# A third context tile loaded two slots ahead, loops written out, logits copied by ScalarE, and an add with its operands in the other order

**Profiler page.** The page is one execution under the profiler, slowest core; times in us unless marked ns, Lnnn a source line. Parts: engine busy times, 40 slices in busy tenths (PEclk is TensorE's granted clock), DMA queues, the critical chain, the costliest instruction groups (busy, mean ns, idle before and its releaser), DMA issues.

```text
span 1920.3 us, 30355 instructions
## 1 busy us (share of the span) xinstructions
PE 1811.7 (94%) x11068; PEld 1570.8 (82%) x11068; DVE 1279.8 (67%) x2890; ACT 1101.8 (57%) x2022; POOL 686.1 (36%) x506
## 2 busy tenths in 40 slices
PE   4988987689999999999999999999999999999997
PEld 3766765578888888888888888888888888888886
DVE  4589888786667665766576657665766576657651
ACT  3567766665556555655555556555655555565542
POOL 0000110235443544354335443534353335333333
PEclk9999997689999999999999999999999999999999
DMA  5256353516554655465546555656555555555544
GB/s 173 88 173 223 131 176 118 151 30 132 100 111 92 121 101 112 90 122 96 116 89 118 102 112 96 117 97 116 94 114 98 115 101 110 98 111 91 96 74 58
DMA packets 177773, 214.36 MB, mean 112 GB/s; under 512 B 20464, under 2 KB 102512, under 8 KB 176608
## 3 DMA queue, kind: packets, MB, share of 16 engines
q0 software_dynamic: 50176, 90.77, 32.1%
q1 hardware_dynamic: 127456, 121.74, 20.2%
HBM read 123.10 MB, written 89.34 MB: 111 GB/s over the span
## 4 chain that ended last, share of the span: by engine, by line
PE 86%; DVE 5%; DMA 3%; ACT 3%; issue 1%; SPq 1%; POOL 0%; POOLq 0%; DVEq 0%; ACTq 0%
PE PS L1004 41%; PE PS L982 34%; PE PS L826 3%; DMA vs<-in_ctx_dram 2%; PE PS L817 2%; PE PS L960 2%; PE PS L765 1%; SPq L457 1%; PE PS L845 1%; PE PS L779 1%; DVE x_lo L1758 1%; DVE stats L1404 1%; ACT one_lo L1180 0%; DVE x_back L1517 0%; DVE h_lo L1765 0%
## 5 line engine op out<-in xcount | busy, mean ns | idle before, releaser
L679 POOL DMA_INDIRECT out_dram<-y_out,rows_now x288 | 482.0, 1674 | 816.1 <-ACT y_out L1319 744.4
L982 PE MATMUL PS<-x_hi,w_hi 128*128 128x270 f32 x1792 | 520.3, 290 | 6.2 <-DVE x_lo L1758 4.3
L982 PE MATMUL PS<-x_lo,w_hi 128*128 128x270 f32 x1792 | 516.8, 288 | 0.0
L982 PE MATMUL PS<-x_hi,w_lo 128*128 128x270 f32 x1792 | 516.5, 288 | 0.0
L1004 PE MATMUL PS<-w_hi,h_hi 128*120 128x512 f32 x1152 | 458.6, 398 | 6.7 <-DVE h_lo L1765 6.7
L1004 PE MATMUL PS<-w_lo,h_hi 128*120 128x512 f32 x1152 | 454.4, 394 | 0.0
L1004 PE MATMUL PS<-w_hi,h_lo 128*120 128x512 f32 x1152 | 453.8, 394 | 0.0
L982 PEld LDWEIGHTS PS<-x_hi,w_hi 128*128 128x128 f32 x1792 | 339.7, 190 | 31.3 <-issue 4.6
L982 PEld LDWEIGHTS PS<-x_lo,w_hi 128*128 128x128 f32 x1792 | 340.4, 190 | 21.1
L982 PEld LDWEIGHTS PS<-x_hi,w_lo 128*128 128x128 f32 x1792 | 339.2, 189 | 0.0
L1004 PEld LDWEIGHTS PS<-w_hi,h_lo 128*120 128x120 f32 x1152 | 209.2, 182 | 58.8
(11 more groups left out here) (194 smaller groups left out, 2281.7 us busy)
## 6 DMA issues: line engine op xcount, KB each, us to landing
w_raw<-in_L_ffn_W_dram SPq DMA_DIRECT2D x128, 256.0 KB, 4.0
w_raw<-in_L_ffn_W_dram SPq DMA_DIRECT2D x64, 512.0 KB, 4.7
x_front<-in_x_dram SPq DMA_DIRECT2D x8, 1024.0 KB, 7.0
vs<-in_ctx_dram SPq DMA_DIRECT2D x32, 256.0 KB, 5.0
maxima<-maxima_rows SPq DMA_DIRECT2D x8, 1024.0 KB, 4.7
x_back<-in_x_dram SPq DMA_DIRECT2D x8, 1024.0 KB, 9.0
out_dram<-x_back SPq DMA_DIRECT2D x8, 1024.0 KB, 7.0
xn_rows<-xn SPq DMA_DIRECT2D x8, 1024.0 KB, 9.6
```

Of the source, the lines that this page charges most:

```text
L679: G.indirect_dma_start(out=out[:, :], out_offset=bass.IndirectOffsetOnAxis(ap=rows_now[0:RT, u % HI:u % HI + 1], axis=0), in_=y_out[0:RT, ...
L982: ins = T.matmul(product_at(k, i), w[:, slot, a, kt * P:(kt + 1) * P], v[:, side, x, kt, :], start=(kt == 0 and n == 0), stop=(kt == 1 and ...
```

**Old kernel.**

| | before |
|---|---|
| median of 3 runs | 1922.05 us (1919.88 to 1924.04) |
| span of the profiled execution | 1920.3 us |
| TensorE busy | 1811.7 us (94%) |
| VectorE busy | 1279.8 us (67%) |
| ScalarE busy | 1101.8 us (57%) |
| GpSimd busy | 686.1 us (36%) |
| context transfers | 32 of 256 KB, median 5.0 us to landing |

**Reference program.**

```
x = x + tanh(g_xattn) * mlstm(layernorm(x), ctx, ctx)      # 4 heads of 128
    ig, fg = gate products of [q, k, v];  log_D = cumsum(log_sigmoid(fg)) differences + ig, causal
    C = (q k^T / sqrt(128)) * exp(log_D - rowmax);  Cn = C / (max(|sum C|, exp(-rowmax)) + 1e-6)
    h = layernorm over each head of (Cn v), times (1 + ln_weight)
x = x + tanh(g_ffn) * moe(layernorm(x))                    # softmax router, top 2 of 8, capacity 1075
    out += p_e * (gelu(xb W1[e] + b1[e]) W2[e] + b2[e])    # hidden size 2048
```

**Change tried.**

- `vs` has three tiles. The context of `ahead`, not of `front`, is loaded in slot b, behind the same wait (outputs of slot b - 1 summed). For batch 0 the load stands in slot -2, right behind the first x tile and ahead of the constants; that of batch 1 stands behind the constants and ahead of the zero stores.
- The loops of all engines are written out, so that every wait has a constant. The increments of `passed` are gone, also those in `row_stats`.
- `copy_logits` moves from VectorE to ScalarE, in a slot between the first copy of `ahead` and the copy of head 3. At the end, that of batch 6 stands between one-hot packs 4 and 5 of ScalarE, that of batch 7 ahead of pack 8.
- In `residual` the add of x has the heads as first operand and x as second.

```diff
+CTX_BUFS = 3
-        vs = [sb(f"vs{p}", [P, ST, NH, VW], F32, a_mem) for p in range(2)]
+        vs = [sb(f"vs{p}", [P, ST, NH, VW], F32, a_mem) for p in range(CTX_BUFS)]
...
             def load_ctx(b):
-                p = b[1] % 2
-                wait_apart(sp, head_summed, at(b, 4, -4))
+                p = b % CTX_BUFS
+                wait_past(sp, head_summed, at(b, 4, 4 - 4 * CTX_BUFS))
                 for t in range(ST):
...
                 when(b, spread_maxima)
                 when(ahead, load_front)
-                when(front, load_ctx)
+                if ahead != 1:
+                    when(ahead, load_ctx)
                 when(last, store_x1)
...
             sp.dma_start(gvec[:, :], ln_w.partition_broadcast(P)).then_inc(const_in, 16)
+            load_ctx(1)
             sp.dma_start(xn_dram[TOK:TOK + P, :], zeros[:, :]).then_inc(xn_stored, 16)
...
-            for b in range(-1, 2):
-                slot((0, b))
-            with sp.Fori(0, (B - 4) // 2) as i:
-                slot((i, 2))
-                slot((i, 3))
-            for b in range(B - 2, B):
-                slot((0, b))
+            for b in range(-1, B):
+                slot(b)
...
+            def copy_logits(b):
+                act.wait_ge(logits_made, START + at(b, 1, 1))
+                A.copy(logits[:, 4 * b:4 * b + ST, :], logit_ps).then_inc(logits_copied, 1)
...
                 when(ahead, copy_front, 0)
+                when(last, copy_logits)
                 when(b, copy_head, 3)
...
-            copy_router(near(LAST_BATCH, -1))
-            lows(4, 7)
+            copy_router(LAST_BATCH - 1)
+            lows(4, 5)
+            copy_logits(LAST_BATCH - 1)
+            lows(5, 7)
...
             copy_router(LAST_BATCH)
+            copy_logits(LAST_BATCH)
             lows(8, 14)
...
                 chain(ins)
-                dve.sem_inc(passed, 1)
                 mv = small[kind][:, 0:2, 0:ST].rearrange("p a t -> p t a")
...
-                    ins = V.tensor_tensor(mine, mine, hs[:, t, :, 0:DH], ALU.add)
+                    ins = V.tensor_tensor(mine, hs[:, t, :, 0:DH], mine, ALU.add)
```

More of the change, by code:

```diff
@@ L211, in build @@
         x_back_in = [sem(f"x_back_in{p}") for p in range(2)]
-        ctx_in_sb = [sem(f"ctx_in_sb{p}") for p in range(2)]
+        ctx_in_sb = [sem(f"ctx_in_sb{p}") for p in range(CTX_BUFS)]
         var_made = [sem(f"var_made{k}") for k in range(3)]
@@ L488, in slot @@
+                sp.dma_start(xn_rows[b], xn[:, :, :]).then_inc(xn_stored, 16)
             def slot(b):
-                ahead, front, back, last = near(b, 2), near(b, 1), near(b, -1), near(b, -2)
+                ahead, front, back, last = b + 2, b + 1, b - 1, b - 2
                 when(b, spread_maxima)
                 when(ahead, load_front)
-                when(front, load_ctx)
+                if ahead != 1:
+                    when(ahead, load_ctx)
                 when(last, store_x1)
@@ L496, in slot @@
                 when(front, store_maxima)
-            slot((0, -2))
+            slot(-2)
             sp.wait_ge(pool_const, 1)
@@ L615, in _ @@
             G.memset(wrouter[:, :, :], 0.0)
-            for p in range(2):
+            for p in range(CTX_BUFS):
                 G.memset(vs[p][:, :, :, DH:VW], 1.0)
@@ L647, in slot @@
                         mask(b, h)
-            for b in range(0, 2):
-                slot((0, b))
-            with pool.Fori(0, (B - 4) // 2) as i:
-                slot((i, 2))
-                slot((i, 3))
-            for b in range(B - 2, B):
-                slot((0, b))
+            for b in range(0, B):
+                slot(b)
             pool.wait_ge(table_made, 1)
@@ L897, in slot @@
             def slot(b):
-                ahead, front, last = near(b, 2), near(b, 1), near(b, -2)
+                ahead, front, last = b + 2, b + 1, b - 2
                 spread = not there(b)
@@ L937, in slot @@
                 when(ahead, turn_front, 2)
-            slot((0, -2))
+            slot(-2)
             pe.wait_ge(consts_ready, 1)
-            for b in range(-1, 2):
-                slot((0, b))
-            with pe.Fori(0, (B - 4) // 2) as i:
-                slot((i, 2))
-                slot((i, 3))
-            for b in range(B - 2, B + 2):
-                slot((0, b))
+            for b in range(-1, B + 2):
+                slot(b)
             tables(6, 12)
@@ L1126, in slot @@
             def slot(b, chain):
-                ahead, front, back, last = near(b, 2), near(b, 1), near(b, -1), near(b, -2)
+                ahead, front, back, last = b + 2, b + 1, b - 1, b - 2
                 when(b, exponentials, 0)
-                if in_slot(b, B - 1):
+                if b == B - 1:
                     lows(0, 2)
@@ L1505, in residual @@
             def residual(b, half, chain):
-                hs = heads[b[1] % 2]
+                hs = heads[b % 2]
                 tiles = range(half * ST // 2, (half + 1) * ST // 2)
-                if not (in_slot(b, B - 1) and half == 0):
+                if not (b == B - 1 and half == 0):
                     dve.wait_ge(heads_normed, at(b, 2, half + 1))
@@ L1628, in slot @@
                 when(back, second_stats, chain)
-                when(last, copy_logits)
                 when(front, gate_tops)
-                if in_slot(b, B - 2):
+                if b == B - 2:
                     slots(0, chain)
@@ L1635, in slot @@
                 when(back, second_norm, chain)
-            slot((0, -2), link)
+            slot(-2, link)
             dve.wait_ge(weights_turned, 1)
@@ L1653, in _ @@
             dve.wait_ge(consts_ready, 1)
-            for b in range(-1, 2):
-                slot((0, b), link)
-            with dve.Fori(0, (B - 4) // 2) as i:
-                chain = Chain(dve, v_chain, i, 2 * V_SLOT)
-                slot((i, 2), chain)
-                slot((i, 3), chain)
-                chain.closed()
-            for b in range(B - 2, B):
-                slot((0, b), link)
+            for b in range(-1, B):
+                slot(b, link)
             head_stats(LAST_BATCH, LAST_STATS)
```

191 lines of the change are left out of this document (81 added, 110 removed).

**Predicted.** VectorE sets the pace in slots 1 to 5, context-load waits (24.3 us on TensorE) bound the start and slot 0. Gains 2.3 + 6.4 + 8.7 + 1.0 + 0.8 + 1.2 + 0.8 + 0 - 1.2 = 20.0 give 1902.0 us, range 1895 to 1911.

**After the run.** New time over old: 0.9945, so faster.

| | before | after |
|---|---|---|
| median, runs of the same chip | 1920.97 us (1917.93 to 1924.04) | 1910.32 us (1910.09 to 1912.27) |
| ratio, 95% interval | | 0.9945 (0.9931 to 0.9959) |
| span of the profiled execution | 1920.3 us | 1908.5 us |
| TensorE's mean granted clock | 0.973 | 0.972 |

The kernel is faster by 0.55% (0.41 to 0.69%), some 10.6 us, and the profiled span is 11.8 us shorter. The forecast was 1902.0 us in a range of 1895 to 1911, with a gain of 20.0. Sign and range hold, the size doesn't: a little more than half of the gain came, and the narrower range of 1898 to 1905, which had a chance of 0.60, is missed.

What follows compares the result with a forecast made beforehand.

Steps and rivals of the forecast that it cites:

- Its own signs of being wrong: Three signs: the second x tile becomes the start's long wait, the seeds stay late, or the adds fall to 690 ns throughout.
- Start: Slots -2 and -1: context 0 loaded before the constants brings VectorE's first gates at 27.7 instead of 30.00, gain 2.3 us.
- SP's queue at the start takes its gain back: Rival: SP's load issues cost up to 1.16 us each, so the start loses 1.2; 16.0 in all, 1906 us, chance 0.13.
- Slot 0: Without TensorE's 7.10 us wait for context 1, head outputs follow ScalarE's exponentials and start earlier: gain 6.4 us.
- Slots 1 to 6: VectorE's seed wait nearly goes in slots 1 to 5 (8.7 us), slot 6 gives 1.0, plus small terms 0.8, 1.2, 0.8.
- the ring through ScalarE stays: Rival: seeds come hardly sooner, slots 1 to 5 give 4 us and slot 6 none; 1908 to 1912 us, chance 0.12.
- Gap after the statistics: VectorE's gap after the statistics falls from 0.15 to 0.04 us without the increment: 1.2 us over about 11 places.
- Logits copy: Moving it off VectorE saves 0.14 us in each of six slots, 0.8 us in all.
- Loops and increments: On VectorE, removed increments give 1.2 us and constant instead of register waits in looped slots 0.8 us; loop jumps 0.
- Order of the add: VectorE's x add with swapped operands gains 0, bounds 0 and 4.5 us; rival that order counts: 1897.5 us, chance 0.06.
- Tail: End of attention: the last logits copy on ScalarE delays its last one-hot packs and the slot table, loss 1.2 us.
- Slower by code fetches: Rival: the longer straight code must be fetched, four stalls (23 us) make the kernel slower, about 1925 us, chance 0.04.

Runs made afterwards that it cites:

- e3: The changed kernel with two context tiles and loads one slot ahead again, its other parts kept: 1921.30 us, ratio 1.0002 to the kernel before.
- e1: The changed kernel with context 1 loaded later, behind the zero stores and the second x tile: 1904.97 us, ratio 0.9907 to the kernel before.
- e2: The changed kernel with SP's start order first x tile, constants, context 0, zero stores, second x tile, context 1: 1905.27 us, ratio 0.9919.
- e8: The kernel before with only its loops written out and the extra semaphore increments gone: 1922.70 us, ratio 0.9987.
- e11: The changed kernel with two context tiles, loads one slot ahead and seven extra TensorE transposes before its wait for normalised x: 1917.95 us, ratio 0.9974.
- e4: The changed kernel with seven extra identity transposes on TensorE ahead of its wait for the normalised x, batches 0 to 4: 1906.65 us, ratio 0.9925.
- e6: The e4 kernel with the logits copy back on VectorE, in the slots and at the tail: 1904.56 us, ratio 0.9897 to the kernel before.
- e5: The e4 kernel with the x add's operands in the old order, x first: 1907.86 us, ratio 0.9912 to the kernel before.
- e7: The changed kernel with seven extra TensorE transposes, context 1 loaded behind the second x tile, and two one-hot packs ahead of the last logits copy: 1902.13 us.
- e10: The changed kernel with seven extra TensorE transposes, context 1 loaded behind the second x tile, and the logits copy back on VectorE: 1901.52 us, ratio 0.9895.

**Why the prediction was right and where it was wrong.**

- **Bound and sign: right.** Context loads ended TensorE's waits, the third tile takes all of them away, and it carries the whole gain (e3).
- **Its own signs of being wrong:** two of the three came. The second x tile is the start's long wait (6.29 us), and the seeds stay late in three slots. The adds stayed as they were.
- **Start: wrong, +2.3 forecast, -2.06 measured.** Two steps failed. SP was costed by the length of the added issues alone; the small DMA behind each group took 1.67 and 1.13 us more than before. And the x tile took 1.0 longer from its issue to its use; why, no run shows: with context 1 behind it instead of ahead it still took 6.50 (e1), and 7.96 in e2. First gates came 3.0 late. That is the rival "SP's queue at the start takes its gain back", and e1 confirms its mechanism. Its price of 3.5 was too low because the clock went down as well: TensorE idled 3.47 us for the gate rows, whose copy stands on ScalarE behind the seeds of the late x tile, and the following sums ran at the lower level (1.4 us). The trace of before flattered the old start here: in its profiled execution the first gate products took 1.07 us for eight, in e3, e8 and e11, with the same loads, 1.93 to 1.94, and their first marks stand at 36.93, 38.44 and 37.25 instead of 34.74. So the loss of 2.06 is partly the luck of one execution.
- **Slot 0: mechanism right, gain above its bounds,** 6.4 forecast with 5.5 and 7.0 as bounds, 7.35 measured. The step held: exponentials, then head outputs. The slot also kept a higher clock than before, 0.92 against 0.85 in its window, and no run takes the two apart. The working has a slip: five copies at a pace of 0.86 us from 42.87 would end at 47.2; its 45.5 goes with 0.54, and the row after has five in 3.2 us (44.69 to 47.92).
- **Slots 1 to 6: the mechanism right, the sum wrong.** Seeds, logits, increments and register waits were to give 12.5 (8.7 + 1.0 + 0.8 + 1.2 + 0.8); 6.05 came, and slots 3 and 4 gave nothing (-0.06 and -0.51). Slots 2 to 4 lose 4.6 to the clock: in e4, which holds them at 1.00, slots 1 to 6 take 195.22 us instead of the changed kernel's 199.81. Against slots 3 and 4 of before, which ran at 1.00 too, those of e4 are 1.55 and 1.08 shorter, and slot 5 of the changed kernel is 32.46 long where about 32.3 was forecast. Slot 6, at 1.00 in both, gave 0.38 of its 1.0. The step that failed is the choice of slot 4 as a model of all at an unchanged clock: slots 1, 2 and 5 of before stood at 0.95, and slots 3 and 4, which ran at 1.00, fell to 0.95 with the change, though TensorE waits less in them than before. This is the rival "the ring through ScalarE stays", with the low clock named there: the copies do hand over at 0.86 pace (141.18, 142.03, 142.89, 143.74 in slot 3), and the measured 1910.3 lies in its 1908 to 1912. It deserved more than 0.12: the old trace had the low clock in three of its slots 1 to 5.
- **The range held partly by luck.** 1910.3 lies 0.7 us inside its upper end, by two losses that the forecast had as rivals one at a time.
- **The split among the small terms: wrong where it can be seen.** Gap after the statistics 0.04: right. Logits copy 0.8: nothing (e6), since VectorE's start moved by 0.10, not 0.14, and GpSimd's mask fell on the normalisation. Loops and increments: slots shorter at equal clock in e8, nothing to be told from zero in the time.
- **Order of the add: right,** nothing (e5).
- **Tail: right,** 1.2 forecast, 1.1 measured between the last logit rows and the slot table; and avoidable (e7, e10).
- **Slower by code fetches: out.** TensorE's longest issue row at the hand-over is 5.86 us where it was 5.79, and no new one appears.

Open: why the clock falls in slots 2, 3 and 4 of the changed kernel and not in slot 5 with the same rows; in e1 it falls in slots 2 and 5, in e2 in slot 4. The place moves with the start, and no run fixes what decides it; the length of TensorE's waits alone doesn't. Nor is it settled how much of the 1.0 us gained behind the slot table belongs to the change: from the table to the first product of the experts it is 18.62 us before and 17.81 after, but 17.51 to 19.39 in the eleven runs.

**What to carry to other kernels.**

When a wait of an engine goes, ask what it waits for next, and for TensorE what clock that leaves; a slot measured at one clock level is no model for slots at the other, so read the granted clock of every slot before multiplying. A load moved to the front of a queue is paid by everything behind it, so put early only what is used first, and the rest behind the load that ends the chain. A copy moved to a less busy engine is free only where that engine has no work behind it that another waits for.

**What the runs showed of the hardware that was not expected.**

- Identical sequences of TensorE with the same two waits (0.99 and 0.73 us) ran at either clock level: 1.92 or 1.06 us for eight transposes. Slots with longer waits (0.50 and 1.93 us) ran at the full clock. Seven transposes of no use in the wait made each low slot 1.6 us shorter.
- At the start, a small DMA issued on SP's queue right behind four transfers of 256 KB took 1.56 to 2.01 us of the queue (2.01 and 1.56 in the changed kernel, 1.91 in e1, 1.80 in e2); the same two instructions took 0.34 and 0.43 in the kernel before, not behind such a group. It is no general price: in the slots the load of an x tile and the store of one right behind such a group took 0.55 (70.44 us) and 0.62 (101.54 us). The Trainium skill ("Perfetto Trace Analysis", DMA Instruction — HWDGE (DVE, Sync)) says that an issue's span includes waiting for the unit that makes the descriptors; that fits the row, and no run here shows which part it is.
- GpSimd's mask takes 0.63 us where nothing of this kind lies beside it. Beside VectorE's normalisation it took 0.69 and the normalisation 2.23 instead of 1.92; beside two adds it took 0.85 (e5) and the adds 1.73 instead of 1.29. So both engines get longer, VectorE by about half the mask or more (0.31 and 0.44). The Trainium skill ("SBUF — State Buffer", Terms) has the loser block fully; the rows show only the lengths, not which engine was held and when, so they don't decide this.
